# First attention of a decoder layer: probabilities transposed by VectorE in 32x32 blocks instead of by TensorE

### What is the reference?

```python
q = jnp.einsum('bsd,hed->bhse', x, W_Q)
k = jnp.einsum('bsd,hed->bhse', x, W_K)
v = jnp.einsum('bsd,hed->bhse', x, W_V)
scores = jnp.einsum('bhse,bhme->bhsm', q, k) * scale
scores = jnp.where(causal, jnp.float32(-1000000000.0), scores)
pattern = jax.nn.softmax(scores, axis=-1)
z = jnp.einsum('bhsm,bhme->bhse', pattern, v)
out = jnp.einsum('bhse,hde->bsd', z, W_O)
x = layernorm(x + out)
x = layernorm(x + xattn(x, ctx))     # second attention, 16 heads of 16, latent keys and values
x = layernorm(x + ffn(x))            # softmax-weighted experts of rank 64
```

### What was edited?

In every unit VectorE writes `pT` from `probn` in 32x32 blocks with five transposes: one over all 128 partitions for the columns 32 to 63 of each slot, two of 32 partitions for the upper left blocks, and two of 32 partitions that overwrite the upper right blocks with the transposed lower left ones. The lower left blocks of `pT` are set to zero once, since the causal upper right blocks of `probn` are zero. TensorE's four transposes and ScalarE's copy of a unit are dropped. The scores now lie in `b_s` in the order of the pairs.

```diff
@@ GpSimd
             def norm(s, first=False):
                 pool.wait_ge(recip_done, s + 1)
                 if not first:
-                    pool.wait_ge(t_ready, s)
+                    pool.wait_ge(pt_ready, s)
@@ ScalarE
-            def evac_pT(s):
-
-                act.wait_ge(t_ready, s + 1)
-                act.copy(pT[0:ROWS, :, 0:S],
-                         b_t[0:ROWS, :].rearrange("p (a m) -> p a m", m=SLOT)[:, :, 0:S]).then_inc(pt_ready, 1)
...
-                        evac_pT(s - 1)
...
@@ VectorE
+            def transposes(s, first=False):
+                dve.wait_ge(pn_ready, s + 1)
+                if first:
+                    for r in range(2):
+                        dve.memset(pT[SLOT * r + BLOCK:SLOT * (r + 1), :, 0:BLOCK], 0.0).then_inc(pT_zero, 1)
+                else:
+                    dve.wait_ge(z_ready, s * 2)
+                dve.transpose(pT[:, :, BLOCK:SLOT], probn[:, :, BLOCK:SLOT]).then_inc(blocks_done, 1)
+                for r in range(2):
+                    upper = slice(SLOT * r, SLOT * r + BLOCK)
+                    dve.transpose(pT[upper, :, 0:BLOCK], probn[upper, :, 0:BLOCK])
+                dve.wait_ge(blocks_done, s + 1)
+                for r in range(2):
+                    upper, lower = slice(SLOT * r, SLOT * r + BLOCK), slice(SLOT * r + BLOCK, SLOT * (r + 1))
+                    ins = dve.transpose(pT[upper, :, BLOCK:SLOT], probn[lower, :, 0:BLOCK])
+                ins.then_inc(pt_ready, 1)
+
@@ VectorE, group
                     row_sums(s)
                     if not begin:
                         evac_z_lo(s - 1, (i - 1) % G)
+                    transposes(s, begin)
@@ VectorE, last group
             center(last)
             row_sums(last)
             evac_z_lo(last - 1, G - 1)
+            transposes(last)
             add_o(LAST - 1)
             center(last + 1)
             row_sums(last + 1)
             evac_z_lo_unit(last, 0)
+            transposes(last + 1)
             center(last + 2)
             evac_z_lo_unit(last + 1, 1)
             row_sums(last + 2)
+            transposes(last + 2)
...
             center(last + 3)
             row_sums(last + 3)
+            transposes(last + 3)
             evac_z_lo_unit(last + 2, 2)
             max2(0)
             sub2(0)
@@ TensorE
-            def transposes(s):
-
-                pe.wait_ge(pn_ready, s + 1)
-                for t in range(4):
-                    mm = pe.transpose(b_t[0:ROWS, t * P:t * P + ROWS],
-                                      probn[0:ROWS, 2 * t:2 * t + 2, :].rearrange("p a m -> p (a m)")[:, 0:ROWS],
-                                      ident[0:ROWS, 0:ROWS])
-                mm.then_inc(t_ready, 1)
-
             def scores(s, first=False):
 
                 if not first:
                     pe.wait_ge(mask_done, s)
-                for t, c, r in ((t, c, r) for t in range(4) for c in range(2) for r in range(2)):
-                    b = 4 * t + 2 * r + c
+                for b in range(NB):
+                    pair, r = b // 2, b % 2
                     if b == 0:
                         pe.wait_ge(qk_evac, s * 4 + 2)
                     if b == NB // 2:
                         pe.wait_ge(qk_evac, s * 4 + 4)
                     cols = slice(b * S, (b + 1) * S)
-                    mm = pe.matmul(b_s[SLOT * r:SLOT * r + S, t * P + SLOT * c:t * P + SLOT * c + S],
+                    mm = pe.matmul(b_s[SLOT * r:SLOT * r + S, pair * SLOT:pair * SLOT + S],
                                    qT[:, cols], kT[:, cols], start=True, stop=True)
                 mm.then_inc(s_ready, 1)
@@ TensorE, group and last group
-                        transposes(s - 1)
                     scores(s, begin)
...
```

More of the change, by code:

```diff
@@ L22 @@
 SLOT = 64
+BLOCK = 32
 ROWS = SLOT + S
@@ L166, in build @@
             sem("exp_done"), sem("sum_done"), sem("recip_done"), sem("pn_ready"))
-        t_ready, pt_ready = sem("t_ready"), sem("pt_ready")
+        blocks_done, pt_ready, pT_zero = sem("blocks_done"), sem("pt_ready"), sem("pT_zero")
         z_ready, z_hi, z_lo = sem("z_ready"), sem("z_hi"), sem("z_lo")
@@ L574, in group @@
                             split_hi(m, qk_cols(m, 1), w_landed(m, 0))
-                    else:
-                        evac_pT(s - 1)
                     if i == 2:
@@ L613, in _ @@
                     split_hi(n, qk_cols(n, G - 1), w_landed(n, NG - 1))
-            evac_pT(last - 1)
             evac_z_hi(last - 1, G - 1)
@@ L629, in _ @@
                     split_hi(O_, half(O_, 0), w_landed(O_, NG - 1))
-            evac_pT(last)
             split_hi(O_, half(O_, 1), w_landed(O_, NG - 1))
@@ L637, in _ @@
                 evac_qk(last + 2, n)
-            evac_pT(last + 1)
             evac_z_hi_unit(last + 1, 1)
@@ L704, in _ @@
             split_hi(K_, w1_cols, w_landed(K_, NG))
-            evac_pT(last + 2)
             evac_q2(0)
@@ L709, in _ @@
             evac_z_hi_unit(last + 2, 2)
-            evac_pT(last + 3)
             evac_z_hi_unit(last + 3, 3)
@@ L1030, in sub2 @@
                 elif p < 2:
-                    dve.wait_ge(*((p2_zeroed, 1), (t_ready, NH))[p])
+                    dve.wait_ge(*((p2_zeroed, 1), (pt_ready, NH))[p])
                 dve.wait_ge(max2_done, p + 1)
@@ L1363, in latent_values @@
                     pe.wait_ge(mask_done, NH)
-                elif n == 1:
-                    pe.wait_ge(pt_ready, NH)
                 elif n in (4, 7):
@@ L1521, in _ @@
             qk_unit(last, 0)
-            transposes(last - 1)
             scores(last)
@@ L1528, in _ @@
             qk_unit(last + 1, 1)
-            transposes(last)
             scores(last + 1)
@@ L1533, in _ @@
             qk_unit(last + 2, 2)
-            transposes(last + 1)
             scores(last + 2)
@@ L1554, in _ @@
             scores(last + 3)
-            transposes(last + 2)
             queries(0)
@@ L1559, in _ @@
             scores2(0)
-            transposes(last + 3)
             latent_values(0)
```

### What did one profiled run look like?

One profiled execution on the slowest core, in us unless ns is written; L12 is line 12 of the kernel. 1 busy time (PEld: TensorE's weight loads), 2 busy tenths in 40 slices (PEclk: granted clock), 3 DMA queues, 4 the chain that ended last, 5 costly groups with the idle time before them and its releaser, 6 DMA issues.

```text
span 283.6 us, 8145 instructions
## 1 busy us (share of the span) xinstructions
PE 274.4 (97%) x3404; PEld 242.6 (86%) x3404; DVE 152.0 (54%) x316; ACT 150.0 (53%) x305; POOL 93.6 (33%) x114
## 2 busy tenths in 40 slices
PE   7989999999999999999999999999999998999993
PEld 3768999889999988999998899999898767889992
DVE  3565677711155441115554011555798999467675
ACT  3574676640267754035775403636569956753342
POOL 7514335610126621022662002412313674521003
PEclk9999999999999999999999999999999999999999
DMA  7822900440000161000014100200000000000012
GB/s 204 233 73 82 363 7 3 138 181 15 0 2 2 38 254 31 14 0 2 2 62 164 23 9 2 75 5 0 2 2 3 2 2 2 2 1 2 0 40 92
DMA packets 9459, 15.17 MB, mean 53 GB/s; under 512 B 3600, under 2 KB 6416, under 8 KB 9424
## 3 DMA queue, kind: packets, MB, share of 16 engines
q1 hardware_dynamic: 9280, 14.53, 15.9%
q10 hardware_dynamic: 144, 0.13, 0.1%
HBM read 12.82 MB, written 0.92 MB: 48 GB/s over the span
## 4 chain that ended last, share of the span: by engine, by line
PE 90%; DMA 3%; ACT 2%; DVE 1%; SPq 1%; issue 1%; POOL 0%; POOLq 0%
PE b_qk L1151 30%; PE b_vo L1151 29%; PE b_st L1225 5%; PE b_z L1242 5%; DMA raw<-weights 3%; PE b_st L1151 3%; PE b_st L1209 2%; PE b_z L1465 2%; PE b_qk L1423 2%; PE b_z L1258 2%; PE b_st L1434 2%; PE b_vo L1452 1%; PE b_vo L1391 1%; PE b_z L1151 1%; PE b_vo L1494 1%; PE b_qk L1417 1%
## 5 line engine op out<-in xcount | busy, mean ns | idle before, releaser
L513 ACT COPY qkT<-b_qk 128x448 f32<-128x448 f32 x64 | 34.0, 532 | 55.6 <-PE b_qk L1151 55.2
L396 POOL TENSOR_TENSOR w_l<-raw,w_h 128x256 fp32r<-128x256 f32 (+1 forms) x43 | 41.3, 976 | 48.6 <-ACT w_h L499 48.6
L1151 PE MATMUL b_qk<-xt_h,w_h 128*128 128x448 f32 x120 | 44.3, 369 | 0.0
L1151 PE MATMUL b_qk<-xt_l,w_h 128*128 128x448 f32 x120 | 43.6, 363 | 0.0
L1151 PE MATMUL b_qk<-xt_h,w_l 128*128 128x448 f32 x120 | 43.5, 363 | 0.0
L389 POOL TENSOR_TENSOR probs<-probs,rinv 120x448 f32<-120x448 f32 x16 | 15.1, 942 | 61.8 <-DVE rinv L833 61.8
L822 DVE TENSOR_TENSOR probs<-b_st,mask 120x448 f32<-120x448 f32 x16 | 10.0, 624 | 44.9 <-PE b_st L1225 44.9
L852 DVE TENSOR_TENSOR acc<-b_vo,acc 128x512 f32<-128x512 f32 (+1 forms) x16 | 10.0, 624 | 44.4 <-PE b_vo L1151 44.4
L1151 PE MATMUL b_vo<-w_h,z_h 128*128 128x256 f32 x112 | 31.7, 283 | 0.0
L1151 PE MATMUL b_vo<-w_h,z_l 128*128 128x256 f32 x112 | 31.3, 280 | 0.0
L1151 PE MATMUL b_vo<-w_l,z_h 128*128 128x256 f32 x112 | 31.3, 280 | 0.0
(11 more groups left out here) (182 smaller groups left out, 600.3 us busy)
## 6 DMA issues: line engine op xcount, KB each, us to landing
raw<-weights SPq DMA_DIRECT2D x17, 512.0 KB, 4.6
v<-v SPq DMA_DIRECT2D x56, 16.0 KB
acc<-x SPq DMA_DIRECT2D x1, 896.0 KB, 7.6
raw<-weights SPq DMA_DIRECT2D x2, 384.0 KB, 9.1
out<-acc SPq DMA_DIRECT2D x3, 256.0 KB, 2.2
ctx_raw<-ctxT SPq DMA_DIRECT2D x2, 238.0 KB, 8.8
xraw<-xT SPq DMA_DIRECT2D x2, 224.0 KB, 3.6
xraw<-xT SPq DMA_DIRECT2D x1, 448.0 KB, 5.1
```

The source lines that it names most:

```text
L396: pool.tensor_tensor(cols(w_l), cols(raw), cols(w_h).bitcast(F32), ALU.subtract).then_inc(w_lo[m], 1)
L513: act.copy(dst[:, (n // 2) * HALF:(n // 2 + 1) * HALF], b_qk[n % 2][:, 0:HALF]).then_inc(qk_evac, 1)
L1151: last = pe.matmul(out_, a, b, start=(start and n == 0), stop=(stop and n == len(steps) - 1), **kw)
```

### How fast was the old version?

| | |
|---|---|
| time, median of 3 runs | 284.6 us |
| the profiled execution, its own time | 285.32 us |
| its span | 283.6 us |
| TensorE matmul busy | 274.4 us (97%) |
| TensorE weight load busy | 242.6 us (86%) |
| VectorE busy | 152.0 us (54%) |
| ScalarE busy | 150.0 us (53%) |
| GpSimd busy | 93.6 us (33%) |
| chain that ended last, TensorE's share | 90% |
| granted TensorE clock | 1.0 of full |

### What was predicted before the run?

TensorE was taken to bound the kernel where the change acts. The terms -2.8 + 1.9 + 1.0 + 0.6 summed to +0.7 us, no change that matters, for a forecast of 285.3 us, range 282.0 to 290.5.

### Did it help?

Change in run time: +3.8%.

The kernel became slower: 295.38 us (median of 4 runs, 293.51 to 296.2) against 284.26 us (median of 4), a ratio of 1.0379 with a 95% interval of 1.0324 to 1.0434. That is 11.1 us; the two profiled spans, 283.6 and 294.5 us, are 10.9 us apart.

A forecast was written before the change was run, and what follows sets the result against it.

The forecast's parts named there:

- What bounded the kernel before: Where the change acts, TensorE was taken as the bound: busy 97% of the span and 90% of the chain of waits.
- the price of a transpose: Five VectorE transposes of 256 elements a partition, estimated from a 0.42 us addition with a little overlap: 2.0 us a unit.
- Room in the middle: In middle units VectorE is idle from 141.56 to 144.56, so 3.0 us of room take 2.0 us at no cost.
- The gain of 0.2 us a unit, 2.8 us in all: TensorE sheds four transposes, but the scores' second half waits for ScalarE's copy: about 0.2 us over some 14 units, 2.8 us.
- The first group, put at 0.6 us: In the first group VectorE is also well used, so 0.6 us of loss was added.
- The last two units: TensorE loses 1.9 us at the product awaiting z's low part; late output additions and moments cost it an estimated 1.0 us.
- The prediction's way to slower: Transposes take 4.0 us a unit, overrunning the room by 1.0 us in a dozen units and doubling the end loss: about 299 us.

### Why was the prediction wrong?

The main cause of the 11.1 us is that VectorE had no room for 2.1 us of transposes a unit in two places: in the first group of four units (5.4 us) and at the last two units (6.1 us: 3.2 us of stalls and 2.9 us of half clock behind the second). With the first four and the last two units put back on TensorE the kernel took 284.08 us, against 284.39 us before, measured beside it, and 295.38 us with all units on VectorE.

The prediction's sum was -2.8 (TensorE's relief) + 1.9 and 1.0 (stalls of TensorE at the last units) + 0.6 (the first group) = +0.7 us. In the same terms the traces give -0.6 + 2.2 + 1.0 + 5.4, and 2.9 us for the clock, a term that the sum did not have: 10.9 us, the difference of the two profiled spans.

**What bounded the kernel before, and the price of a transpose: right.** TensorE made up 90% of the chain of waits before the change; after it TensorE makes up 70% and VectorE 11%, as VectorE now sets the pace where it has no room. No row had a VectorE transpose; taken from a 128x256 addition of 0.42 us, five of them were put at 2.0 us. They took 2.12 us. The Vector Engine (DVE) Microarchitecture Reference of the Trainium skill, section 3.8, says that the reorder array sustains one element per cycle per lane in its transpose mode. The trace fits that: 0.45 us for a transpose of 128x256 fp32 beside 0.42 us for the addition of the same size.

**Room in the middle: right.** 3.0 us of idle time of VectorE were said to take the transposes at no cost. The idle time before the centring fell from 2.96 us to about 0.7 us, and the units there took 7.48, 7.41 and 7.33 us from centring to centring where they had taken 7.47 us.

**The gain of 0.2 us a unit, 2.8 us in all: the form was right, the size was not.** The scores did break in two and wait for ScalarE's copy. But from the last query and key matmul to the product with v the unit gained 0.13 us (1.68 to 1.55): from the end of the copy to that product it took 0.62 us (141.47 to 142.09), where the prediction had 0.53. And in two of four units the query and key matmuls themselves ran slower, one every 206.4 ns in one unit and every 203.6 ns in another instead of every 200.0, which took back up to 0.14 us a unit. Over the ten units behind the first group the gain was 0.6 us. What slowed those matmuls stays open.

**The first group, put at 0.6 us: this step failed, by 4.8 us.** The prediction measured VectorE's room in a unit of the middle, 3.0 us, and for the first group only said that VectorE was well used. There VectorE's key expansions for the second attention take 2.46 us more a unit, and the idle time before the centring was 1.04 us. 7.86 us of unit less 1.04 plus 2.12 is 8.94, and the units became 8.99 us long. The late centring held up the exp, the exp held up ScalarE's copies behind it, and TensorE stood idle for those. With only these four units back on TensorE the kernel took 288.83 us and the units were 7.86 us again. Behind this are two mechanisms: in unit 0 the transposes stood in front of the low parts of the context that TensorE waits for (moved behind them, the first group ended 1.9 us earlier and the kernel took 291.56 us), and in units 1 to 3 it is the sum of the work in VectorE's list, with 0.64 us in it in which it waits for the exp (with the transposes behind the expansions the units stayed at 9.00 us and the kernel took 294.64 us).

**The last two units: right in both stalls.** TensorE was forecast to lose 1.9 us at the last product with v and 1.0 us at the transposes of the normalised x; it lost 2.2 and 1.0 us. As forecast, that product waited for the low part of z, 2.71 us; before the change its last wait was 0.15 us for ScalarE's copy of the transposed probabilities.

**What was missing: the clock.** The 2.7 us in which TensorE had nothing to do were followed by 6.6 us at a granted clock of 0.52, in which 96 matmuls took 2.9 us longer. With that time filled by twelve matmuls of zeros, the same kernel with the same stall took 292.56 us, 2.8 us less. The prediction counted a stall of TensorE at its own length only. The page TensorE: Matmul & The Clock Gate of the Trainium skill, Part 1, tells that the throttled clock of 1.2 GHz is the default and that activity releases it. The trace agrees: the granted clock was 1.00 up to the idle time (205.0 to 209.5 us), 0.92 over the idle time, 0.52 behind it and 1.00 again from 219 us.

The prediction's way to slower, transposes at twice the estimate for about 299 us, is not what happened: they took 2.12 us a unit and not 4.0, and the middle, where it put most of the loss, lost nothing.

### What carries over to other kernels?

When work moves to an engine that is half idle, subtract it from that engine's idle time in each stage by itself, above all in the first and last rounds, which carry work that the steady rounds don't; the room of a steady round says nothing of them. A stall of TensorE that follows dense work should be counted with the half clock that may come behind it, here 1.5 to 2.8 us behind a stall of 2.7 us. And what TensorE is relieved of can be hidden in a latency already: of 0.5 us of transposes a unit only 0.13 us came back, since the copy behind them had to be waited for anyway.

### What did the runs show of the hardware?

- A VectorE transpose takes nearly the same time on 32 partitions as on 128: 0.414 us median for 32x256 fp32, 0.445 us for 128x256. The two that read and write different partitions took 0.438 us. The page VectorE: DVE Perf Modes of the Trainium skill, section The three transpose paths, has VectorE's transpose as 32x32 blocks that go straight to SBUF; that is how it is used here. At this one size, 256 elements a partition, its cost is counted in instructions and not in partitions.
- The same stall of 2.7 us before the same product cost 2.8 us of half clock in one kernel (12.83 us to the next transposes of x, where at full clock it was 10.02 us) and 1.5 and 1.6 us in two others (11.52 and 11.58 us). So runs of kernels that keep the stall can differ by 1.3 us for that reason alone. Runs of one kernel differ too: of the four of the changed kernel, three had a mean granted clock of 0.987 or 0.988 and took 295.2 to 296.2 us, and one had 0.993 and took 293.5 us. TensorE's idle times of 0.9 to 1.6 us in the first group left the granted clock at 1.00.
- At a granted clock of 1.00, 128x448 matmuls followed one another every 200.0 ns in every unit of the kernel before. In all seven traces of kernels with the middle units' transposes on VectorE they followed every 206.4 to 206.8 ns in the third unit of each middle group (units 6 and 10, counted from 0), every 203.2 to 203.6 ns in the fourth (7 and 11), and every 200.0 ns (within 0.5) in units 5, 8, 9 and 12. In unit 15 they followed every 206.4 or 206.8 ns in the five kernels with unit 14's transposes on VectorE, and every 200.0 ns in the two that had them on TensorE. What does it wasn't tried.
